# First edge stage of a two-layer graph network: DVE's four vector pairs made behind its scalar pairs, POOL's eight in the later rounds

### What does this kernel compute?

```python
m0 = s @ Wm_ss * dist * INV8 + jnp.einsum('eui,ei->eu', v, r_vec) @ Wm_vv * (INV_SQRT3 * INV_SQRT32)
m1 = (s @ Wm_sv)[:, :, None] * r_vec[:, None, :] * INV8 + jnp.einsum('eui,uw->ewi', v, Wm_vs) * dist[:, :, None] * INV_SQRT32
...
msg = jnp.concatenate([m0, m1.reshape(e, 96)], axis=-1)
agg = jax.ops.segment_sum(msg, row, num_segments=n)
...
u0 = jnp.einsum('nu,nv,uvw->nw', xs, a0, Wu_ss) * INV64 + jnp.einsum('nui,nvi,uvw->nw', xv, a1, Wu_vv) * (INV_SQRT3 * INV32)
u1 = jnp.einsum('nu,nvi,uvw->nwi', xs, a1, Wu_sv) * INV_SQRT2048 + jnp.einsum('nui,nv,uvw->nwi', xv, a0, Wu_vs) * INV_SQRT2048
```

### Which lines change?

The letters of `VV` say who makes which vector pair: DVE's four were pairs 1, 4, 7 and 10 and are now 0 to 3; POOL's eight are now 4 to 11. `VV_AT` sums pairs 0 to 3 in rounds 0 and 1 and the other eight in rounds 2 to 7. DVE makes its four right behind its scalar pairs and before `scale`, no longer inside the rounds.

```diff
-    SS, VV = "PPPPDDDDDDDDDDDD", "PDPPDPPDPPDP"
+    SS, VV = "PPPPDDDDDDDDDDDD", "DDDDPPPPPPPP"
...
-    VV_AT = {0: (0, 1), 1: (2,), 2: (3, 4), 3: (5,), 4: (6, 7), 5: (8,), 6: (9, 10), 7: (11,)}
+    VV_AT = {0: (0, 1), 1: (2, 3), 2: (4,), 3: (5, 6), 4: (7,), 5: (8, 9), 6: (10,), 7: (11,)}
...
                         for q in range(len(SS)):
                             if SS[q] == "D":
                                 pairs_scalar(*c, q)
+                    for q in range(len(VV)):
+                        if c and VV[q] == "D":
+                            pairs_vector(*c, q)
                     if n:
                         scale(*n)
                     for a in range(8):
-                        for q in VV_AT.get(a, ()):
-                            if c and VV[q] == "D":
-                                pairs_vector(*c, q)
                         if n and a == P1_USED_AT:
                             turn_message(*n)
```

### Where does the old version spend its time?

How to read it: one execution, slowest core, us unless ns; L and a number is a source line. 1 busy time by engine, 2 the same in 40 slices (tenths; PEclk the granted TensorE clock), 3 DMA queues, 4 the chain that set the end, 5 groups by cost and what they waited for, 6 DMA issues and landing times. The chain is left out here.

```text
span 5362.2 us, 76910 instructions
## 1 busy us (share of the span) xinstructions
PE 4673.9 (87%) x23337; PEld 2128.6 (40%) x23337; DVE 3819.5 (71%) x6065; ACT 1496.6 (28%) x3216; POOL 3682.8 (69%) x2051
## 2 busy tenths in 40 slices
PE   4886899999999999999999999999957777786999
PEld 3664222222222222222222222222236767674665
DVE  4885787777777777887777877787834444444887
ACT  4553011111111111111111111111046666654775
POOL 1223777777777777777777777777647777774666
PEclk9777899999999999999999999999977777787999
DMA  6886766676766677666676667766624333436886
GB/s 193 291 292 197 179 172 172 171 171 169 169 172 169 171 170 173 171 169 172 171 171 172 172 169 173 170 170 166 147 51 62 60 63 61 63 47 221 308 309 227
DMA packets 620052, 897.80 MB, mean 167 GB/s; under 512 B 211382, under 2 KB 563297, under 8 KB 619966
## 3 DMA queue, kind: packets, MB, share of 16 engines
q1 hardware_dynamic: 402063, 809.96, 53.4%
q0 software_dynamic: 214400, 85.00, 11.1%
q10 hardware_dynamic: 3503, 1.79, 0.2%
HBM read 653.65 MB, written 241.31 MB: 167 GB/s over the span
## 5 line engine op out<-in xcount | busy, mean ns | idle before, releaser
L819 POOL TENSOR_TENSOR e_duoP<-e_x_v,e_a_v 128x1000 f32<-128x1000 f32 x400 | 1070.7, 2992 | 36.7 <-PE e_ps_u L1017 36.3
L1017 PE MATMUL e_ps_u<-e_duoD,t_w_pair 128*64 128x500 f32 x3200 | 823.5, 616 | 175.8 <-DVE e_duoD L883 172.0
L875 DVE TENSOR_TENSOR e_duoD<-e_x_s,e_a_s 128x1000 f32<-128x1000 f32 x600 | 704.2, 1215 | 163.2 <-PE e_ps_u L1017 155.1
L811 POOL TENSOR_TENSOR e_duoP<-e_x_s,e_a_s 128x1000 f32<-128x1000 f32 x200 | 469.9, 2350 | 426.0 <-PE e_ps_u L1017 383.1
L908 DVE TENSOR_TENSOR e_prod<-e_ps_y,e_a_v 128x1500 f32<-128x1500 f32 x400 | 683.4, 1709 | 94.3 <-PE e_ps_r L1072 90.9
L908 DVE TENSOR_TENSOR e_prod<-e_ps_y,e_x_v 128x1500 f32<-128x1500 f32 x400 | 681.6, 1704 | 0.0
L1017 PE MATMUL e_ps_u<-e_duoP,t_w_pair 128*64 128x500 f32 x2400 | 628.9, 617 | 16.6 <-POOL e_duoP L811 16.1
L834 POOL DMA_INDIRECT x<-e_total,e_put x200 | 462.4, 2312 | 240.2 <-DMA x<-e_total,e_put 113.0
L1061 PE MATMUL e_ps_y<-e_sT,t_w_vec 64*128 64x500 f32 x1600 | 459.2, 663 | 3.5 <-DVE e_prod L908 3.4
L1072 PE MATMUL e_ps_r<-e_prod,t_sum_x 128*32 128x500 f32 x2400 | 445.4, 634 | 9.3 <-DVE e_prod L908 9.3
L1072 PE MATMUL e_ps_r<-e_prod,t_sum_a 128*32 128x500 f32 x2400 | 415.5, 595 | 28.8 <-DVE e_prod L908 28.8
(11 more groups left out here) (200 smaller groups left out, 8117.3 us busy)
## 6 DMA issues: line engine op xcount, KB each, us to landing
e_a_v<-a_v SPq DMA_DIRECT2D x600, 250.0 KB
e_a_s<-a_s SPq DMA_DIRECT2D x400, 250.0 KB
e_x_v<-x_v SPq DMA_DIRECT2D x300, 250.0 KB
e_x_s<-x_s SPq DMA_DIRECT2D x200, 250.0 KB
n_pre<-agg SPq DMA_DIRECT2D x49, 768.0 KB, 6.6
n_odd<-agg_odd SPq DMA_DIRECT2D x49, 768.0 KB, 7.6
agg<-e_zero SPq DMA_DIRECT2D x200, 187.5 KB
agg_odd<-e_zero SPq DMA_DIRECT2D x200, 187.5 KB
```

The source lines that it names most:

```text
L811: nc.gpsimd.tensor_tensor(out[:, :, :], bcast(x_s[:, k, :], 1, 2), a_s[:, 2 * m:2 * m + 2, :], ALU.mult).then_inc(made_p, 1)
L819: nc.gpsimd.tensor_tensor(out[:, :, :], bcast(x_v[:, i, k, :], 1, 2), a_v[:, i, 2 * m:2 * m + 2, :], ALU.mult).then_inc(made_p, 1)
L875: nc.vector.tensor_tensor(out[:, :, :], bcast(x_s[:, k, :], 1, 2), a_s[:, 2 * m:2 * m + 2, :], ALU.mult).then_inc(made_d, 1)
L1017: ins = nc.tensor.matmul(ps_u[half, 0:GE], T["w_pair"][:, first + n, :], x[:, n, :], start=(q == 0), stop=(q == len(BOTH) - 1))
```

### How long did it take before?

| | before |
|---|---|
| time, median of 3 | 5375.58 us |
| profiled execution, its own time | 5364.0 us |
| its span | 5362.2 us |
| PE busy | 4673.9 us (87%) |
| DVE busy | 3819.5 us (71%) |
| POOL busy | 3682.8 us (69%) |
| ACT busy | 1496.6 us (28%) |
| mean granted clock of TensorE | 0.908 |

### What happened to the run time?

New time over old: 1.0692, so slower.

The kernel after the change took 5748.19 us (median of 4 runs, 5742.64 to 5753.41) beside 5379.46 us for the kernel before (median of 4): a ratio of 1.0692, 95% interval 1.0671 to 1.0713. It is slower by 369 us.

A forecast was written before the change was run, and what follows sets the result against it. TensorE was taken to bound the first edge stage. Per group, 1 to 3 us less standstill, 1 us at the end and 0 to 2 us of lower-clock sums, likeliest 3.6, gave 180 us over 50 groups: 5195 us, range 5090 to 5300.

The forecast's parts named there:

- The step that failed: First edge stage: DVE's vector pairs fill its 6.8 us attribute wait; 1 to 3 us less TensorE standstill per group.
- The rival: First edge stage: DVE's pairs beside POOL's products take 2.66 us or more, 1 us net per group, 5425 us; slower: 0.06.
- The transfers sooner: Next group's x_v spread: POOL's last pair ends some 5 us sooner, so queued transfers, the attributes among them, start sooner.
- The lower clock: TensorE's sums after its standstill, 1.94 us against 1.06 before: 0 to 2 us less per group.
- The end of the group: DVE loses its pairs of rounds 2 to 6 and should no longer lag there: about 1 us per group.
- The gain that was forecast: First edge stage: likeliest 3.6 us less per group, 180 us over 50 groups.

### Why was the prediction wrong?

It forecast 5195 us, faster; the kernel took 5748.19 us, slower by 6.9%.

**The main cause.** DVE's products with both operands in SBUF nearly stop while POOL's products run, and the change put them next to POOL's first two runs in each group. DVE's third vector pair took 7.2 us in most groups instead of 1.2, the first scaling product 5.97 us (median) instead of 0.67, so the first weighed product came late and TensorE stood still for 12.7 us per group where it had stood for 3.6. With POOL's vector pairs held back until DVE had made its scaling products, and nothing else altered, pairs and scaling fell to 1.20 and 0.66 us, the standstill to 1.35 us and the kernel to 5135.6 us, 4.3% below the kernel before. The 11.3 us by which the standstill fell are the 6.0 and 5.3 us that the pair and the scaling product had lost. Held back only until DVE's pairs were made, it kept 5.6 us of standstill and took 5413.5 us.

**The step that failed.** The prediction moved DVE's vector pairs into DVE's wait for the edge attributes, let the first pair, 1.18 us, leave TensorE's path and counted "1 to 3 us less standstill"; the standstill grew by about 9 us instead. The step took the durations of DVE's products as fixed, wherever they stand. The 1.18 us were read in a place between two of POOL's runs, where nothing held the pair. The trace before had the warning: DVE's vector pairs took 1.18 us twice and 2.93 us twice in one group, 2.66 us in another and 2.17 us in the mean, while scalar pairs of the same shape took 1.19 us. The gain from the pair alone was not there either: with only the first pair made early in the kernel before, that took 5361.65 us beside 5358.25, and TensorE waited 3.6 us for the first weighed product in place of 3.6 us for the pair.

**The rival was named, and mis-sized.** The prediction's way to end slower was DVE's pairs beside POOL's products, at 2.66 us each and 1 us per group net, 5425 us. The measured loss was 7.8 us per group. Two things were missing in it: one product can be held through POOL's whole run of two products (7.2 us beside a run of 5.3), where 2.66 us had allowed for 1.5 us more; and the scaling products, which also have both operands in SBUF, are held too. The chance of 0.06 was too small for a cost that the trace before showed in part.

The Trainium skill, in "SBUF — State Buffer", section "SBUF: two separate sides", states that DVE and GpSimd share a port pair by "an exclusive lock, not a bandwidth split", which a DVE operation with two SBUF inputs takes part in against a GpSimd operation that reads SBUF. The traces agree in kind: 5.96 us beside a POOL run of 5.29 us, and 1.70 us, unchanged, for weighing products with one operand in PSUM. Its rule that whoever starts first gets the pair is not borne out by the recorded starts: a scaling product recorded 0.6 us before POOL's run still took 6.47 us, and the third vector pair, 0.8 us before, 7.22 us. But a scatter of POOL was still on record at both moments, so the true order is not shown.

**The transfers sooner: right, and harmful.** The next group's spread was issued 3.9 us sooner relative to the group's end (about 5 were forecast), and DVE stopped waiting for the attributes. In the trace before, that wait had kept the scaling products mostly clear of POOL's run (the first took 1.35 us in the median). With the new order of pairs, but DVE's pairs left behind the scaling, scaling started earlier, met POOL's run for 6.47 us, and the kernel took 5593.1 us.

**The lower clock: no gain, and no further loss.** Behind the standstill of 12.7 us TensorE was granted 0.50 of its clock (1.2 GHz) for at least 4.1 us, and its sums took 1.89 us instead of 1.04. But a stretch at 0.50 had followed the standstill of 3.6 us in the kernel before too (2057.2 to 2060 us of that trace), with sums of 1.94 us, and TensorE was busy for no longer than before in all (4636.5 against 4673.9 us). With the standstill at 1.35 us the granted clock stayed at 1.00 (2.4 GHz) and the loss was gone.

**The end of the group: right, and small.** DVE had held TensorE up there for 0.6 us (18.4 us in 31 waits); after the change that wait is gone. The prediction had counted 1 us.

**The gain that was forecast is there**, once the products don't meet: with POOL held back until the scaling was done, 223 us less than the kernel before (5358.25 to 5135.64) against 180 forecast. By the stretch from 1500 to 3500 us, 2.4 us per group of it are standstill in all places together (4.2 to 1.8) and 2.3 us TensorE's busy time (62.7 to 60.4), at a mean granted clock of 1.00 instead of 0.96. The kernel that was forecast did not hold POOL back, so this does not make the forecast right.

### What carries over to other kernels?

Before moving a DVE product, look at what POOL runs in the new place, and whether both operands of the DVE product are in SBUF; its duration in the old place says little. A group whose mean is well above its minimum at one shape (here 2.17 against 1.18 us) is telling that already. A wait that looks like waste can be what keeps two engines apart: take it away and see what now meets.

### What did the runs show of the hardware that was not expected?

The time in which DVE is held is counted as busy: its busy time rose by 382.7 us with the same instructions, nearly the 381.2 us by which the span grew. DVE's busy share is no measure of its work here.

How long a product is held differs by how the two engines meet. One DVE product lasted through two POOL products in a row (5.96 us beside 5.29), while in the run with POOL held until DVE's pairs were made, two DVE products took 2.80 and 2.76 us beside a POOL run of 5.21 us. There POOL lost a little too: its first run of a group took 4.58 us beside weighing products where it was held back until the scaling was done. Neither of these runs comes right behind a scatter of POOL; the runs that do took 5.3 to 5.4 us in the groups looked at, with DVE held or not, so that longer time is not DVE's doing. What decides which of the two engines goes first stays open.
